# Drive tables cut into pieces of eight steps, one tensor-engine loop over all 32 steps behind 111 filler products, and unit weights loaded sooner

**Profile.** One profiled execution on the slowest core, in us unless ns is written; L12 is line 12 of the kernel. 1 busy time (PEld: TensorE's weight loads), 2 busy tenths in 40 slices (PEclk: granted clock), 3 DMA queues, 4 the chain that ended last, 5 costly groups with the idle time before them and its releaser, 6 DMA issues.

```text
span 200.9 us, 18439 instructions
## 1 busy us (share of the span) xinstructions
PE 167.9 (84%) x7932; PEld 117.3 (58%) x7932; DVE 146.1 (73%) x787; ACT 128.1 (64%) x573; POOL 130.2 (65%) x337
## 2 busy tenths in 40 slices
PE   0574869888888699999999999999999988998830
PEld 0463547555556566767676667667676755665610
DVE  1563547777776588888888888888888875517895
ACT  3441327777776578888888778878887868533301
POOL 2860476877776877776777677766777772416393
PEclk9997978999999999999999999999999999999995
DMA  6941200002000200020030003001800000000014
GB/s 138 403 165 38 108 5 2 0 9 97 0 0 2 106 0 3 0 104 0 2 105 1 2 0 106 0 2 52 262 2 0 0 5 8 2 3 0 0 52 157
DMA packets 4795, 9.74 MB, mean 48 GB/s; under 512 B 1048, under 2 KB 2976, under 8 KB 4768
## 3 DMA queue, kind: packets, MB, share of 16 engines
q1 hardware_dynamic: 3760, 8.76, 12.8%
q10 hardware_dynamic: 1008, 0.68, 1.1%
HBM read 8.36 MB, written 1.08 MB: 47 GB/s over the span
## 4 chain that ended last, share of the span: by engine, by line
PE 48%; DVE 21%; POOL 12%; issue 9%; ACT 6%; DMA 1%; DVEq 1%; SPq 0%; POOLq 0%
PE p_x L487 17%; PE p_x L479 13%; PE p_gru L505 6%; DVE p_x L899 6%; PE p_gru L499 5%; POOL drv L691 4%; PE p_x L599 3%; ACT t_full L364 3%; DVE p_x L883 2%; DVE q L907 2%; DVE base L886 2%; POOL hat L249 2%; PE p_x L514 2%; DVE p_x L901 1%; DMA lb<-in_l_bias_dram 1%
## 5 line engine op out<-in xcount | busy, mean ns | idle before, releaser
L487 PE MATMUL p_x<-t_full,coup 128*32 128x32 f32 x4096 | 62.5, 201 | 9.7 <-issue 6.5
L487 PEld LDWEIGHTS p_x<-t_full,coup 128*32 128x32 f32 x4096 | 48.5, 114 | 37.4 <-ACT t_full L364 29.9
L364 ACT ACTIVATE t_full<-p_x 128x64 f32<-128x64 f32 x127 | 28.5, 224 | 40.6 <-DVE p_x L899 36.7
L479 PE MATMUL p_x<-z,onto 128*32 128x64 f32 x1024 | 43.1, 232 | 12.7 <-POOL z L700 12.4
L479 PE MATMUL p_x<-q,onto 128*32 128x64 f32 x1536 | 43.4, 223 | 0.0
L505 PE MATMUL p_gru<-whh,hT 128*32 128x192 f32 x512 | 35.7, 337 | 0.3 <-DVE hT L949 0.3
L499 PE MATMUL p_gru<-wih,x 128*32 128x192 f32 x512 | 35.0, 332 | 0.6 <-POOL x L720 0.6
L479 PEld LDWEIGHTS p_x<-z,onto 128*32 128x32 f32 x1024 | 24.8, 111 | 17.2 <-issue 9.1
L479 PEld LDWEIGHTS p_x<-q,onto 128*32 128x32 f32 x1536 | 32.8, 113 | 0.0
L319 ACT ACTIVATE dist<-ixb,kon 128x256 f32<-128x256 f32 x64 | 31.8, 500 | 0.1
L899 DVE SCALAR_TENSOR_TENSOR p_x<-p_x,g 128x64 f32<-128x64 f32 x96 | 21.9, 228 | 12.6 <-PE p_x L487 8.4
(11 more groups left out here) (103 smaller groups left out, 295.0 us busy)
## 6 DMA issues: line engine op xcount, KB each, us to landing
ixb<-grid_scratch SPq DMA_DIRECT2D x8, 512.0 KB, 3.7
xT<-in_x_dram SPq DMA_DIRECT2D x1, 928.0 KB, 8.6
wih<-in_w_ih_dram SPq DMA_DIRECT2D x1, 768.0 KB, 5.4
whh<-in_w_hh_dram SPq DMA_DIRECT2D x1, 768.0 KB, 6.8
out_dram<-drv SPq DMA_DIRECT2D x4, 128.0 KB, 1.7
out_dram<-drv ACTq DMA_DIRECT2D x4, 128.0 KB, 1.7
coup<-in_coup_t_dram SPq DMA_DIRECT2D x1, 256.0 KB, 3.0
wkT<-in_wk_t_dram SPq DMA_DIRECT2D x1, 256.0 KB, 4.2
```

Source lines behind the costliest of these rows:

```text
L364: nc.scalar.activation(t_full[:, :], src, ACT.Tanh).then_inc(t_ready, 1)
L479: nc.tensor.matmul(bank[s][32 * j:32 * j + 32, :], onto[:, ONTO.index((s, k)), 32 * j:32 * j + 32], source, start=first, stop=False, skip_ ...
L487: ins = nc.tensor.matmul(bank[s][32 * j:32 * j + 32, 32 * rnn:32 * rnn + 32], coup[:, rm, P * rnn + 32 * j:P * rnn + 32 * j + 32], t_full[ ...
```

**Timings so far.**

| what | value |
|---|---|
| time, median of 3 (lowest to highest) | 201.04 us (201.04 to 201.09) |
| profiled execution: its time; span of its trace | 202.74 us; 200.9 us |
| busy: PE, DVE, POOL, ACT | 167.9, 146.1, 130.2, 128.1 us |
| chain that ended last: PE, DVE, POOL, issue, ACT | 48%, 21%, 12%, 9%, 6% |
| drv pieces on POOL (L691), mean: 96, 224, 704 elements | 354, 456, 858 ns |
| drv pieces on ACT (L313), median: 96 elements | 358 ns |
| granted clock 0 to 15 us; 15 to 20; 20 to 25; 25 to 30; 30 to 35; 35 to 180 us | 1.00; 0.76; 0.90; 0.78; 0.87; 1.00 |
| PE busy, 15 to 20 us; 40 to 45 us; 100 to 120 us | 2.27 of 5; 4.30 of 5; 19.60 of 20 |
| first `inject` of steps 0, 1, 2, 3, 4 and 10 starts at | 7.13, 12.40, 21.52, 29.36, 34.27, 66.81 us |

**Reference program.**

```python
# x [32 batches, 32 steps, 256]; cond [32, 256]
def derivative(q, p, drive):
    return (q - q**3 / 3 - p + drive + tanh(q) @ coupling.T + bias,
            0.08 * (q + 0.7 - 0.8 * p))
# per step: four stages (RK4, dt 0.01) of (q, p) from drive = x[:, t]; clip to +-20
x = x + q_of_every_step                      # stage L0: q0 = p0 = cond
# GRU over the 32 steps, h0 = cond:
#   gi = x_t @ W_ih + b_ih ; gh = h @ W_hh + b_hh
#   r, z = sigmoid(i_r + h_r), sigmoid(i_z + h_z)
#   n = tanh(i_n + r * h_n) ; h = (1 - z) * n + z * h
x = x + h_of_every_step                      # stage L1
x = x + linear_sample(x, cond)               # stage L2
x = layernorm(x + attention over 8 block sums of 4 rows each)   # stage L3
```

**Modification.** Step 0 now runs inside the loop with all of the unit's products; its first cell is a dummy with zeros in `x1`, so that semaphores count one more, and step 31 is in the loop too. Ahead of it come 92 products of 32 columns and 19 of 256 columns on a zeroed tile. ACT makes six of the eight tables of steps 3 to 9 in its steps 1 and 2; POOL makes the other two, and the tables of steps 10 to 31 in 24 pieces of eight steps (the last of six), one in each of steps 2 to 25, between `zh` and `un`. Both unit weights are issued ahead of the two small bias loads.

```diff
+            sp.dma_start(wih[:, :, :, :], w_ih).then_inc(ld_ih, 16)
+            sp.dma_start(whh[:, :, :, :], w_hh).then_inc(ld_hh, 16)
             sp.dma_start(bsrc[:, :], gate_b).then_inc(ld_bias, 16)
             sp.dma_start(bselw[:, :], kbsel).then_inc(ld_kb, 16)
-            sp.dma_start(wih[:, :, :, :], w_ih).then_inc(ld_ih, 16)
-            sp.dma_start(whh[:, :, :, :], w_hh).then_inc(ld_hh, 16)
...
+            def middle_drive(n):
+                if n == 0:
+                    act.wait_ge(ld_x, 16)
+                i, r = divmod(n, R)
+                nc.scalar.activation(drv[:, FIRST:MIDDLE, i, 32 * r:32 * r + 32], xT[:, FIRST:MIDDLE, 32 * r:32 * r + 32], ACT.Identity,
+                                     bias=dbias[:, i, r:r + 1], scale=1.0 / share(i + 1, 0)).then_inc(middle_act, 1)
...
-                    act.wait_ge(zeroed, 2)
+                    act.wait_ge(warmed, 1)
...
+                    if s > 1 and t in (1, 2):
+                        middle_drive((t - 1) * 3 + s - 2)
...
-            def step(t, later, products, par):
+            def step(t, par):
...
-                if products:
-                    pe.wait_ge(x1_ready, t)
-                    gate_x(par, 0)
+                pe.wait_ge(x1_ready, t + 1)
+                if par:
+                    pe.wait_ge(ld_ih, 16)
+                gate_x(par, 0)
...
+            pe.wait_ge(zeroed, 1)
+            for _ in range(92):
+                nc.tensor.matmul(p_gru[1][0:32, 0:32], bmov[:, 0:32], bmov[:, 0:32], start=True, stop=True, skip_group_check=True)
+            with pe.Fori(0, 9) as _:
+                for _ in range(2):
+                    nc.tensor.matmul(p_gru[1][:, 0:N], bmov[:, 0:P], bmov[:, :], start=True, stop=True, skip_group_check=True)
+            nc.tensor.matmul(p_gru[1][:, 0:N], bmov[:, 0:P], bmov[:, :], start=True, stop=False, skip_group_check=True).then_inc(warmed, 1)
             pe.wait_ge(ld_coup, 16)
             pe.wait_ge(onto_ready, 1)
-            step(0, False, False, 1)
-            pe.wait_ge(bias_ready, 1)
-            pe.wait_ge(bias_act, 2)
-            gate_bias(0)
-            pe.wait_ge(ld_ih, 16)
-            pe.wait_ge(ld_hh, 16)
-            with pe.Fori(1, T - 1, 2) as t:
-                step(t, True, True, 0)
-                step(t + 1, True, True, 1)
-            step(T - 1, True, True, 0)
+            with pe.Fori(0, T, 2) as t:
+                step(t, 1)
+                step(t + 1, 0)
             last_products(1)
...
+            def late_drive(t):
+                chunk, piece = divmod(t - 2, CHUNK)
+                first = MIDDLE + CHUNK * chunk
+                if first < T:
+                    drive(first, min(first + CHUNK, T), piece // R, piece % R)
...
                 if t == 1:
                     pool.wait_ge(ld_x, 16)
-                if t in (1, 2):
-                    for i in (2 * t - 2, 2 * t - 1):
-                        for r in range(R):
-                            drive(FIRST, MIDDLE, i, r)
-                    pool.wait_ge(drv_ready, 4 + 4 * t)
-                if 3 <= t < MIDDLE:
-                    drive(MIDDLE, T, (t - 3) // R, (t - 3) % R)
-                if t == MIDDLE - 1:
-                    drive(MIDDLE, T, 3, 1)
-                    pool.wait_ge(drv_ready, 20)
+                    drive(FIRST, MIDDLE, 3, 0)
+                    drive(FIRST, MIDDLE, 3, 1)
...
                 nc.gpsimd.tensor_tensor(zh[:, :], zg[:, :], hB[:, :], ALU.mult).then_inc(zh_ready, 1)
+                late_drive(t)
                 if t < T:
                     pool.wait_ge(zc_ready, u + 1)
```

More of the change, by code:

```diff
@@ L39 @@
 MIDDLE = 10
+CHUNK = 8
 PEEL = 3
@@ L216, in build @@
             sem("rn_ready"), sem("pre_ready"), sem("un_ready"), sem("hB_ready"), sem("hT_ready"))
-        first_act = sem("first_act")
+        first_act, warmed = sem("first_act"), sem("warmed")
+        middle_act = sem("middle_act")
         h0_ready, un_last, hB_last = sem("h0_ready"), sem("un_last"), sem("hB_last")
@@ L339, in gate_rz @@
             def gate_rz(u):
-                act.wait_ge(gate_psum, u + 1)
+                act.wait_ge(gate_psum, u + 2)
                 nc.scalar.activation(rz[:, :, :].rearrange("p g f -> p (g f)"), p_gru[u_parity[0]][:, 64:192],
@@ L375, in step @@
                         bias_part(0)
+                        act.wait_ge(ld_kb, 16)
+                        nc.scalar.copy(bselb[:, :], bselw[:, :]).then_inc(bias_act, 1)
                     if t == 0 and s == 3:
                         bias_part(1)
-                    if s == 4 and t == 0:
-                        act.wait_ge(ld_kb, 16)
-                        nc.scalar.copy(bselb[:, :], bselw[:, :]).then_inc(bias_act, 1)
+                    if s > 1 and t in (1, 2):
+                        middle_drive((t - 1) * 3 + s - 2)
                     if s == 2:
@@ L514, in keep_warm @@
                     nc.tensor.matmul(bank, bselb[:, :], bmov[:, :], start=True, stop=True, skip_group_check=True)
-            def step(t, later, products, par):
+            def step(t, par):
                 pe.wait_ge(z1_ready, t + 1)
-                if later:
-                    pe.wait_ge(q_kept, t * 4 - 1)
                 inject(1, 0, z[:, 0, :], True)
@@ L525, in step @@
                 pe.wait_ge(clipped, t + 1)
-                if later:
-                    pe.wait_ge(q_kept, t * 4)
                 inject(2, 0, z[:, 1, :], True)
                 inject(2, 1, q1[:, :], False)
-                if products:
-                    pe.wait_ge(x1_ready, t)
-                    gate_x(par, 0)
+                pe.wait_ge(x1_ready, t + 1)
+                if par:
+                    pe.wait_ge(ld_ih, 16)
+                gate_x(par, 0)
                 pe.wait_ge(t_ready, t * 4 + 2)
@@ L540, in step @@
                 inject(3, 2, q2[:, :], False)
-                if products:
-                    gate_x(par, 1)
+                gate_x(par, 1)
                 pe.wait_ge(t_ready, t * 4 + 3)
@@ L550, in step @@
                 inject(4, 3, q3[:, :], False)
-                if products:
-                    pe.wait_ge(hT_ready, t)
-                    gate_h(par, 0)
+                pe.wait_ge(hT_ready, t + 1)
+                if par:
+                    pe.wait_ge(ld_hh, 16)
+                gate_h(par, 0)
                 pe.wait_ge(t_ready, t * 4 + 4)
                 couple(4)
-                if products:
-                    gate_h(par, 1)
-                    gate_bias(1 - par)
+                gate_h(par, 1)
+                if par:
+                    pe.wait_ge(bias_act, 2)
+                    pe.wait_ge(bias_ready, 1)
+                gate_bias(1 - par)
             def last_products(par):
-                pe.wait_ge(x1_ready, T)
+                pe.wait_ge(x1_ready, T + 1)
                 gate_x(par, 0)
                 gate_x(par, 1)
-                pe.wait_ge(hT_ready, T)
+                pe.wait_ge(hT_ready, T + 1)
                 gate_h(par, 0)
                 gate_h(par, 1)
+            pe.wait_ge(zeroed, 1)
[5 more added lines that the diff above has]
+            nc.tensor.matmul(p_gru[1][:, 0:N], bmov[:, 0:P], bmov[:, :], start=True, stop=False, skip_group_check=True).then_inc(warmed, 1)
             pe.wait_ge(ld_coup, 16)
             pe.wait_ge(onto_ready, 1)
-            step(0, False, False, 1)
-            pe.wait_ge(bias_ready, 1)
-            pe.wait_ge(bias_act, 2)
-            gate_bias(0)
-            pe.wait_ge(ld_ih, 16)
-            pe.wait_ge(ld_hh, 16)
-            with pe.Fori(1, T - 1, 2) as t:
-                step(t, True, True, 0)
-                step(t + 1, True, True, 1)
-            step(T - 1, True, True, 0)
+            with pe.Fori(0, T, 2) as t:
+                step(t, 1)
+                step(t + 1, 0)
             last_products(1)
@@ L680, in _ @@
             nc.gpsimd.memset(score[:, :, :], 0.0).then_inc(zeroed, 1)
+            nc.gpsimd.memset(x1[:, 1, :], 0.0).then_inc(x1_ready, 1)
             pool.wait_ge(ld_cond, 32)
@@ L699, in z1, with tables_of @@
             def z1(t):
+                tables_of(t, 0)
                 nc.gpsimd.tensor_tensor(z[:, 0, :], drv[:, t, 0, :], pu[:, :], ALU.add).then_inc(z1_ready, 1)
             def z2(t):
+                tables_of(t, 1)
                 nc.gpsimd.tensor_tensor(z[:, 1, :], drv[:, t, 1, :], pu[:, :], ALU.add).then_inc(z2_ready, 1)
             def z34(t):
+                tables_of(t, 2)
+                tables_of(t, 3)
                 both = pu[:, :].rearrange("p (o w) -> p o w", o=1).broadcast_to([P, 2, W])
                 nc.gpsimd.tensor_tensor(z[:, 2:4, :], drv[:, t, 2:4, :], both, ALU.add).then_inc(z34_ready, 1)
+            def late_drive(t):
[3 more added lines that the diff above has]
+                    drive(first, min(first + CHUNK, T), piece // R, piece % R)
+            def tables_of(t, i):
+                if t == FIRST:
+                    if i < 3:
+                        pool.wait_ge(middle_act, R * (i + 1))
```

(15 more changed lines are left out.)

**Forecast.** Bounds: the tensor engine in late steps (4.47 us), the chain through GpSimd's drive table in steps 3 to 9 (5.28 us), code fetch in the first pass. Forecast: 201.0 - 5.5 (tables) - 4.0 (start) = 191.5 us, range 187.5 to 196.5.

**Outcome.** The edit saved 2.8% of the run time.

The changed kernel takes 196.11 us (median of 4, 195.42 to 196.47) against 201.06 us; the ratio is 0.972, with a 95% interval from 0.965 to 0.979. It is faster, by about 5 us where 9.5 were forecast. The profiled execution of after took 195.82 us and its trace spans 194.0 us. The profiled execution of before was a long one (202.74 us), so the spans differ by 6.9 us, some 2 us more than these medians do. Executions of one kernel fall into a fast and a slow group: the ratios and intervals in this text compare fast ones alone, the medians are of all.

The account below looks back on a forecast made before the run.

Parts of the forecast that it names:

- The tables: Steps 3 to 9: 0.48 us pieces in GpSimd's idle time replace 0.87 us drive tables in the chain, gaining 5.5 us.
- The start: Steps 0 to 2: less code ahead and fillers hide some code fetch, engine enters step 0 warm, gaining 4 us.
- The reduced clock: Steps 0 to 2: part of the excess, around the issue gaps; engine would enter step 0 warm; not sized separately.
- The way to the other side: Fillers end 3 us late, pieces overrun GpSimd's idle time by 0.3 us in 16 steps: 203.3 us; slower, chance 0.07.

**Why the prediction came out high on one term.**

The changed kernel took 196.1 us, inside the range of 187.5 to 196.5 us but 0.4 us from its upper end, and 4.6 us above the forecast of 191.5. One of the two terms was right; with the other at nothing the sum would have been 201.0 - 5.5 = 195.5 us. That the range still held is owed to its width.

**The tables (forecast 5.5 us): right.** The prediction held that a piece of 0.48 us would fit into GpSimd's idle time ahead of `un`, and that steps 3 to 10 would then run at the tensor engine's pace. The piece measured 0.48 us, a step with one 4.47 us, and steps 3 to 10 went from 42.2 to 36.5 us in the traces. The tables changed alone took the kernel from 201.6 to 196.8 us, and everything else of the change, without the tables, left it at 200.6 us, a ratio of 0.9975 with an interval that includes 1. This is the main cause of the measured outcome: the 0.87 us tables left the chain that ran from the cell to the next z, and steps 3 to 10 became 5.74 us shorter.

**The start (forecast 4 us): mis-sized; by the medians it gave 1 us or less.** The start is the loop over all steps, the fillers ahead of it and the earlier unit weights. The step that failed is that filler time would hide part of the fetch of code, so that steps 0 to 2 would shrink from 22.2 us to about 18. They ended at 28.47 us where they had ended at 28.93. Four things stand in its place; the second and the third are worked out from rows of the traces, and no run separated them.

First, the tensor engine's first pass is paced by code that comes in blocks. Counted from the rows, a product in a loop once, it stopped before after 219, 345, 471 and 597 products of code, and after the change after 218 (95 of the fillers, 123 of step 0), 343 and 469: 125 or 126 apart, each with a weight load and a matmul. The stops ended at 13.28, 18.49, 22.49 and 26.90 us before, and at 13.25, 18.04 and 21.97 us after. The distances are 3.9 to 5.2 us, while 126 products at the late pace (241 in 4.47 us) last 2.3 us. The traces also hold the blocks themselves. Both pages list a DMA queue of kind instruction, with 9 packets before and 6 after, each of 16,384 bytes:

```profile
q8 instruction: 9, 0.15, 0.3%
...
q8 instruction: 6, 0.10, 0.2%
```

The first of them landed at 11.83, 17.22, 21.02 and 25.49 us before, and at 11.87, 16.61 and 20.58 us after, each 1.3 to 1.5 us ahead of the end of a stop. In all eight kernels, these two and the six of the experiments, the stops for code in steps 0 to 2, 24 of them, ended 1.2 to 1.6 us behind such a landing. The Trainium skill, in Runtime: NRT & Kernel Launch, section Instruction fetch mechanics, says that an engine's instructions are refilled in 16 KiB blocks of 256 instructions and that the cost of crossing a block is mostly hidden. The spacing and the 16,384 bytes agree; the cost doesn't, since single stops in these traces took up to 3.2 us.

Second, the fillers didn't bring the first block sooner. It began to move at 10.82 us before and at 10.94 us after, though the engine had started its 92nd product of code at 9.2 us before and at 3.5 us after. From 5 to 11 us the loads kept the DMA engines busy to a share of 0.93 or more in both traces, and to 0.30 and 0.33 in the half microsecond behind; with the start changed alone it was still 0.90 there, and the first block began at 11.40 us. So it fits that the loads held the block back, but no run moved them.

Third, what the shorter code saved was given back by where it was spent. A whole block less is needed before the loop repeats, three stops in place of four, but the fillers stand in the code where step 0 stood. At the second stop's end the old kernel was 345 products into its steps, about a step and a half; the new one was 343 - 95 = 248 into them, just past one. With the tables changed and the old start kept, steps 0 to 2 even ended at 27.22 us, 1.25 us sooner in the one trace of each than with both. The new start gets that back later: steps 11 to 31 took 94.74 us against 96.11, and 0.9 us of it is step 31 (4.79 us against 5.67, from clip to clip), which stopped 1.04 us for code of its own when it stood behind the loop. With the old tables step 31 gained as much, 4.51 us against 5.41. This, and not the fillers, is the part of the start that shows in the traces.

Fourth, a new wait hid under the same limit. With the weights issued first, `bsrc` and `bselw` came late and the scalar engine's second tanh of step 0 waited for them. With these loads put back ahead of the weights the tensor engine reached the same product 2.2 us sooner, at 10.01 us, and then stood until 13.25 us for code; the kernel took 195.5 us.

**The reduced clock.** The prediction counted it among the excess and expected the fillers to bring the engine into step 0 warm. They did: the first 32 passes of a coupling took 0.48 us, where they had taken 0.68, and 0.65 with the fillers gone (before, after, without fillers):

```profile
7.32 0.68 PE L487 MATMUL p_x<-t_full,coup 128*32 128x32 f32 x32
...
7.56 0.48 PE L498 MATMUL p_x<-t_full,coup 128*32 128x32 f32 x32
...
7.18 0.65 PE L498 MATMUL p_x<-t_full,coup 128*32 128x32 f32 x32
```

It was worth little, as the stops for code bounded the start all the same: with the fillers gone altogether the kernel took 197.4 us against 196.9 with 30 large ones, within the spread. Later on, the granted clock after the change is 1.00 up to 180 us, where it had fallen to 0.76, 0.90, 0.78 and 0.87 between 15 and 35 us, after the first long stop; but the fillers don't assure that, as the last section shows.

**The way to the other side.** The prediction's strongest case for a slower kernel priced late fillers at 3 us and pieces that overrun GpSimd's idle time at 4.8 us. The last filler ended at 7.49 us and step 0 began at 7.42 us, 0.3 us later than before. In steps 11 to 25 the pieces cost 0.3 us in all, in step 13 (4.76 us against 4.47 with the start changed alone); in the other steps the two traces agree within 0.02 us.

Open: what sets the moment at which a block begins to move, and so why the first stop ends at about 13.3 us in four of the kernels and at 15.5 us with large fillers only. With 30 large fillers, with none, and with the small ones in a loop the first block began at 12.83, 13.15 and 16.83 us, 0.9, 0.9 and 1.4 us after the engine had come to its 93rd product of code, which is one block ahead of the stop; there it follows progress. Progress alone doesn't account for the 10.8 to 11.4 us of the other five. Progress and the loads together would; that is inferred, not tested.

**What to carry to other kernels.**

Work that stands in a cyclic chain between engines is worth its full length, and cut into pieces that fit the idle time of its engine it costs next to nothing (0.3 us in 15 steps here): look for an idle time with a fixed releaser, and size the piece by it. In a short kernel, count the instructions that an engine passes through for the first time, and see whether gaps of issue come at equal distances of code and behind the packets of an instruction queue; if they do, taking away another wait there can just lengthen the gap, as it did here (2.2 us won, a stop 2.2 us longer). Before a gap is priced as hidden by earlier idle time, ask what releases it.

**What was not expected of the hardware.**

A loop of four small products cost far more than the products: 84 took 8.02 us in the loop, where 92 unrolled took 2.64 us. That is 0.38 us for each pass of the loop.

Fillers did not hold the clock in one run. With the start changed alone, 111 fillers ran until 7.2 us, and yet the granted clock fell from 1.00, its upper level of 2.4 GHz, to a mean between that and the lower one of 1.2 GHz. The windows of that run (stretch, its length, busy us of PE, PEld, DVE, ACT and POOL with instruction counts, granted clock, DMA share, GB/s):

```profile
5.00:10.00 5.00, 3.44 (x75) 1.43 (x73) 1.80 (x12) 1.28 (x5) 2.90 (x10) 1.00 0.89 352
10.00:15.00 5.00, 3.02 (x102) 2.31 (x106) 1.12 (x6) 1.96 (x8) 2.00 (x4) 0.57 0.41 165
15.00:20.00 5.00, 4.33 (x154) 3.00 (x144) 2.43 (x13) 1.07 (x7) 2.45 (x7) 0.74 0.32 101
```

The trace records the lower level from 10.74 to 17.56 us. The fall lies in a wait of 1.56 us for the scalar engine, until 11.29 us; but the changed kernel waited 1.94 us at that place, until 11.13 us, and its clock did not fall. So what decides it isn't shown.

And without fillers the 32 passes of a coupling took 0.65 us from 7 to 16 us and 0.48 us and less from 17 us on, while the granted clock read 1.00 throughout. The trace has no record of the clock ahead of 16.90 us there, ahead of 10.78 us before and ahead of 6.95 us after, and the column reads 1.00 where there is none. So the 1.00 given for 0 to 15 us before the change doesn't say at what speed the products of step 0 ran: their 0.65 to 0.68 us for a coupling until 10 us is the pace that the trace with 30 large fillers shows where it records the lower level (0.66 us at 21.30 us, within 20.49 to 23.90 us).
